# Moving the identity additions and the W2 remainder between engines in a quantised residual adapter stack

**Trace summary.** How to read it: one execution, slowest core, us unless ns; L and a number is a source line. 1 busy time by engine, 2 the same in 40 slices (tenths; PEclk the granted TensorE clock), 3 DMA queues, 4 the chain that set the end, 5 groups by cost and what they waited for, 6 DMA issues and landing times.

```text
span 512.8 us, 5602 instructions
## 1 busy us (share of the span) xinstructions
PE 467.8 (91%) x2160; PEld 396.8 (77%) x2160; DVE 378.2 (74%) x307; ACT 335.5 (65%) x279; POOL 71.0 (14%) x54
## 2 busy tenths in 40 slices
PE   1998569693998889999999999999999999999997
PEld 1976448382887678888888888888888888888885
DVE  5995298787747899999998995899589958500100
ACT  6877698693677859939974978297928983013001
POOL 1023421101202200023021101120032003100000
PEclk9999779887899999999999999999999999999999
DMA  8999892289237510583177107820583048302002
GB/s 278 375 336 252 186 237 47 43 235 343 32 125 240 184 31 2 185 333 61 42 293 228 17 0 266 276 36 1 208 305 66 0 148 297 54 0 83 0 1 82
DMA packets 27830, 76.01 MB, mean 148 GB/s; under 512 B 3232, under 2 KB 15776, under 8 KB 22816
## 3 DMA queue, kind: packets, MB, share of 16 engines
q1 hardware_dynamic: 16800, 66.81, 35.2%
q0 software_dynamic: 11008, 8.92, 12.3%
HBM read 56.84 MB, written 9.96 MB: 130 GB/s over the span
## 4 chain that ended last, share of the span: by engine, by line
PE 69%; DMA 8%; DVE 8%; issue 7%; ACT 6%; SPq 2%; POOL 1%; ACTq 0%; DVEq 0%
PE x2p L619 36%; PE acc L641 26%; DVE y L485 3%; DMA w1b<-w 2%; DMA w1b<-eye 2%; PE x2p L630 2%; ACT mask L366 2%; PE acc L594 2%; PE acc L651 1%; DMA rows<-own_rows 1%; PE acc L653 1%; DVE tq L466 1%; DVE tq L473 1%; ACT tq L351 1%; DVE y L493 1%
## 5 line engine op out<-in xcount | busy, mean ns | idle before, releaser
L619 PE MATMUL x2p<-xs,w1b 128*128 128x256 f32 x1024 | 231.9, 388 | 22.2 <-DMA w1b<-eye 15.6
L619 PEld LDWEIGHTS x2p<-xs,w1b 128*128 128x128 f32 x1024 | 199.1, 195 | 53.7 <-issue 11.1
L351 ACT ACTIVATE tq<-xs,magic,rdelta 128x2048 f32<-128x2048 f32 (+1 forms) x80 | 139.3, 1750 | 39.7 <-DMA xs<-x 30.9
L485 DVE COPY_PREDICATED y<-mask,tq 128x2048 f32<-128x2048 int16 (+1 forms) x70 | 142.7, 2038 | 8.2 <-ACT mask L366 7.1
L366 ACT ACTIVATE mask<-absx,negtop 128x2048 bf16<-128x2048 f32 (+1 forms) x70 | 115.6, 1651 | 2.5 <-DVE y L485 2.5
L466 DVE TENSOR_SCALAR tq<-tq,par 128x2048 f32<-128x2048 f32 (+1 forms) x80 | 85.4, 1076 | 28.6 <-ACT tq L351 28.6
L307 POOL DMA_DIRECT2D w1b<-eye x32 | 53.9, 1685 | 327.6 <-DMA w1b<-w 221.2
L641 PE MATMUL acc<-w2h,x2h 128*128 128x512 f32 x256 | 83.1, 404 | 9.1 <-ACT w2h L420 5.5
L641 PE MATMUL acc<-w2h,x2l 128*128 128x512 f32 x256 | 81.4, 397 | 0.0
L473 DVE TENSOR_SCALAR tq<-tq,ylow,yhigh 128x2048 f32<-128x2048 f32 (+1 forms) x70 | 79.3, 1133 | 0.0
L641 PE MATMUL acc<-w2l,x2h 128*128 128x512 f32 x256 | 77.1, 389 | 0.0
(11 more groups left out here) (59 smaller groups left out, 235.6 us busy)
## 6 DMA issues: line engine op xcount, KB each, us to landing
w1b<-w SPq DMA_DIRECT2D x32, 1024.0 KB, 6.6
xs<-x SPq DMA_DIRECT2D x7, 1024.0 KB, 7.3
out<-outb SPq DMA_DIRECT2D x14, 512.0 KB, 3.0
w1b<-w2n SPq DMA_DIRECT2D x4, 1024.0 KB, 11.2
w1b<-eye POOLq DMA_DIRECT2D x32, 128.0 KB, 4.1
ring<-w2t SPq DMA_DIRECT2D x6, 512.0 KB, 9.0
w2l<-ring POOLq DMA_DIRECT2D x6, 512.0 KB, 8.3
ua<-e_dram SPq DMA_DIRECT2D x16, 128.0 KB, 2.5
```

The lines of the kernel that those rows point to most:

```text
L351: nc.scalar.activation(tq[:, n % TQ, 0:width(n)], x_part(c), ACT.Identity, bias=magic[:, 0:1], scale=rdelta[:, g:g + 1]).then_inc(t_ready, 1)
L485: nc.vector.copy_predicated(y[:, 0:width(n)], mask[:, n % MK, 0:width(n)].bitcast(i16), tq[:, n % TQ, 0:width(n)]).then_inc(chosen, 1)
L619: last = nc.tensor.matmul(x2p[:, o // 2, o % 2 * T:(o % 2 + 1) * T], w1b[:, o, at:at + P], xs[:, slot, k, :], start=(o % 2 == 0 and k == 0 ...
```

**Timings so far.**

| what | before |
|---|---|
| time, median of three | 514.0 us |
| profiled execution: its own time | 514.54 us |
| profiled execution: span | 512.8 us |
| TensorE busy | 467.8 us (91%) |
| VectorE busy | 378.2 us (74%) |
| ScalarE busy | 335.5 us (65%) |
| TensorE busy in 40 to 60, 60 to 80, 120 to 140 us | 12.59, 14.98, 13.20 us |
| granted clock in the same windows | 0.91, 0.74, 0.74 |
| TensorE busy from 200 to 460 us | 260 us |
| VectorE, narrow chain 0 | 7.04 to 30.16 us |
| VectorE, narrow chain 1 | 30.09 to 69.27 us |
| VectorE, narrow chain 2 | 69.18 to 96.28 us |
| VectorE, narrow chain 3 | 96.19 to 124.97 us |

**Computes.**

```python
# x: (8, 256, 1024) f32, one adapter id a and one labeler id l for each batch
gi  = sum(|x|[..., None] <= thresholds)            # 8 groups
q   = (clip(round(x / d[gi]) + zp[gi], 0, 63) - zp[gi]) * d[gi]
x   = x + where(gi == 8, 0, q)                     # x1
x   = x + x @ W1[a].T                              # x2, W1[a] is 1024 x 1024
x   = x + x @ W2.T + 0.5 * (x @ A2[l]) @ B2.T      # x3, W2 shared by all batches
out = x + (x @ B3[a].T) @ A3[a].T                  # rank 16
```

**Patch.** For the first batch W1 is used without its identity, and TensorE adds the identity as eight products `eye x x1` into the same banks; the later batches keep the DMA. W2's identity is added by VectorE to each staged tile, and VectorE also subtracts the high part to give the remainder, so ScalarE's negated copy and the accumulating DMAs for W2 are gone. The narrow chains use half a slot each of `tq`, `mask` and `absx`, which gives six, four and two places in place of three, two and one. A table moves from the second half of `xs` slot 1 to `y`, and batch 1's x is loaded ahead of its store. The steps of the side tasks move.

```diff
-        gsb = flat(xs[:, 1, HALF:KT, :]).rearrange("p (a k r) -> p a k r", a=NA, k=KT)
+        gsb = y[:, CN:CH].rearrange("p (a k r) -> p a k r", a=NA, k=KT)
...
+        def units(n, slots):
+            return {n % (2 * slots)} if narrow(n) else {2 * (n % slots), 2 * (n % slots) + 1}
+        def last_user(n, slots):
+            return max((m for m in range(max(0, n - 2 * slots), n) if units(m, slots) & units(n, slots)), default=-1)
+        def place(t, n, slots):
+            if narrow(n):
+                u = n % (2 * slots)
+                return t[:, u // 2, u % 2 * CN:(u % 2 + 1) * CN]
+            return t[:, n % slots, :]
...
             for j in range(PAIRS):
                 sp.wait_ge(g_tiles, 2 * (j + 1))
                 load_w1(a0, j)
+                if j == PAIRS - 1:
+                    load_x(1)
                 load_w2(j)
             load_w2(PAIRS)
             sp.wait_ge(g_ready, 2)
             sp.dma_start(g_dram.rearrange("a p k r -> p a k r"), gsb).then_inc(g_out, 16)
-            sp.wait_ge(g_out, 16)
-            load_x(1)
-            load_v(a0, lab0)
             for h in range(EH):
                 sp.wait_ge(e_ready, 2 * EH)
                 sp.dma_start(e_dram.rearrange("(h a) r n -> h (a r) n", h=EH)[h], outb[:, h, :]).then_inc(e_out, 16)
+            sp.wait_ge(g_out, 16)
+            load_v(a0, lab0)
             for k in range(ST, KT):
                 load_w2(k)
             sp.wait_ge(e_out, 16 * EH)
-            sp.wait_ge(w2l_ready[0], w2l_count(ST))
+            await_remainder(sp, ST)
             load_u(a0)
...
-            for j in range(PAIRS):
-                w1_diagonal(0, j)
-                w2_diagonal(j)
-            for k in range(PAIRS, ST):
-                w2_diagonal(k)
-            for k in range(ST):
-                w2_remainder(k)
-            for k in range(ST, KT):
-                w2_diagonal(k)
-            for k in range(ST, KT):
-                w2_remainder(k)
             for b in range(1, B):
                 for j in range(PAIRS):
                     w1_diagonal(b, j)
...
-        ACT_G, ACT_E = 10, 12
-        ACT_W2 = (13, 13, 14, 14, 15, 25, 25, 26)
+        ACT_G, ACT_E = 10, (13, 13, 14, 14)
+        DVE_EYE = (12, 12, 13, 13, 14, 20, 21, 22)
+        ACT_W2 = (15, 16, 17, 18, 19, 23, 24, 25)
+        DVE_W2 = (16, 17, 18, 19, 20, 23, 24, 25)
...
-                if n >= TQ:
-                    act.wait_ge(chosen, n - TQ + 1)
+                if last_user(n, TQ) >= 0:
+                    act.wait_ge(chosen, last_user(n, TQ) + 1)
...
-                    act.wait_ge(w2_diag[k % ST], 16 * (k // ST + 1))
+                    act.wait_ge(w2_diag, k + 1)
                     nc.scalar.activation(w2h[:, k, :], stage[k % ST], ACT.Copy).then_inc(w2h_ready, 1)
-                    nc.scalar.activation(w2l[:, k, :], stage[k % ST], ACT.Copy, scale=-1.0).then_inc(w2n_ready, 1)
...
-                        if s == (G - 1 if at == G - 1 and b else at + 2):
+                        if s == (G - 1 if at == G - 1 else at + 2 if b else at + 3):
                             round_x2(b, h)
...
+                for k in range(KT):
+                    if n == DVE_W2[k]:
+                        dve.wait_ge(w2h_ready, k + 1)
+                        nc.vector.tensor_tensor(w2l[:, k, :], stage[k % ST], w2h[:, k, :].bitcast(f32),
+                                                ALU.subtract).then_inc(w2l_ready, 1)
+                    if n == DVE_EYE[k]:
+                        dve.wait_ge(stage_in[k % ST], 16 * (k // ST + 1))
+                        diag = stage[k % ST][:, k * P:(k + 1) * P]
+                        nc.vector.tensor_tensor(diag, diag, eye[:, :], ALU.add).then_inc(w2_diag, 1)
...
-                        pe.wait_ge(w1_ready[o // 2], 16 * (b + 1))
+                        if first:
+                            pe.wait_ge(w1_in[o // 2], 16)
+                        else:
+                            pe.wait_ge(w1_ready[o // 2], 16 * b)
...
+                    if first and o in parts:
+                        nc.tensor.matmul(x2p[:, o // 2, o % 2 * T:(o % 2 + 1) * T], eye[:, :], xs[:, slot, o, :],
+                                         start=(o % 2 == 0 and o in FRONT), stop=False, skip_group_check=True)
```

More of the change, by code:

```diff
@@ L39, in quantised_residual_adapter_stack @@
     STEPS = len(CHAINS) * G
+    NARROW = 4
+    CN = HALF * T
     DUP = 64
@@ L135, in quantised_residual_adapter_stack @@
         out_ready = sem("out_ready")
-        w2_diag = [sem(f"w2_diag{c}") for c in range(ST)]
-        w2n_ready = sem("w2n_ready")
+        w2_diag = sem("w2_diag")
         x2h_ready = sem("x2h_ready")
@@ L153, in quantised_residual_adapter_stack @@
         w2h_ready = sem("w2h_ready")
-        w2l_ready = [sem(f"w2l_ready{c}") for c in range(ST)]
+        w2l_ready = sem("w2l_ready")
         block = ctx.enter_context(nc.Block())
@@ L159, in group_of, with narrow, width, abs_part @@
             return G - 1 - n % G
-        def width(n):
-            b, lo, hi = CHAINS[n // G]
-            return (hi - lo) * T
+        def narrow(n):
+            return n // G < NARROW
+        def units(n, slots):
[7 more added lines that the diff above has]
+            return t[:, n % slots, :]
+        def width(c):
+            return CN if c < NARROW else CH
+        def abs_part(c):
+            return absx[:, c % 2 * CN:(c % 2 + 1) * CN] if c < NARROW else absx[:, :]
         def x_part(c):
@@ L171, in chain_after, with await_remainder @@
             return 2 * (b + 1) if b < 1 else b + 3
-        def w2l_count(k):
-            return 16 * (k // ST + 1)
+        def await_remainder(engine, k):
+            engine.wait_ge(w2l_ready, k + 1)
         def selections(n):
@@ L225, in load_w2 @@
                 if k >= ST:
-                    sp.wait_ge(w2l_ready[k % ST], w2l_count(k - ST))
+                    await_remainder(sp, k - ST)
                 sp.dma_start(stage[k % ST], w2t[k, :, :]).then_inc(stage_in[k % ST], 16)
@@ L291, in _ @@
             pool.wait_ge(b_in, 64)
[L293 to L302, removed]
             def w1_diagonal(b, j):
@@ L348, in multiple @@
                         act.wait_ge(x_in[b % 2], 16 * ((b + 1) // 2))
-                if n >= TQ:
-                    act.wait_ge(chosen, n - TQ + 1)
-                nc.scalar.activation(tq[:, n % TQ, 0:width(n)], x_part(c), ACT.Identity, bias=magic[:, 0:1],
+                if last_user(n, TQ) >= 0:
+                    act.wait_ge(chosen, last_user(n, TQ) + 1)
+                nc.scalar.activation(place(tq, n, TQ), x_part(c), ACT.Identity, bias=magic[:, 0:1],
                                      scale=rdelta[:, g:g + 1]).then_inc(t_ready, 1)
             def absolute(c):
-                act.wait_ge(y_cut, c)
-                nc.scalar.activation(absx[:, 0:width(G * c)], x_part(c), ACT.Abs).then_inc(abs_ready, 1)
+                if c > 1:
+                    act.wait_ge(y_cut, c - 1 if c < NARROW else c)
+                nc.scalar.activation(abs_part(c), x_part(c), ACT.Abs).then_inc(abs_ready, 1)
             def exceeds(n):
@@ L362, in exceeds @@
                         act.wait_ge(negtop_ready, 1)
-                    if n > MK:
-                        act.wait_ge(chosen, n - MK + 1)
+                    if last_user(n, MK) > 0:
+                        act.wait_ge(chosen, last_user(n, MK) + 1)
                     g = group_of(n)
-                    nc.scalar.activation(mask[:, n % MK, 0:width(n)], absx[:, 0:width(n)], ACT.Relu,
+                    nc.scalar.activation(place(mask, n, MK), abs_part(n // G), ACT.Relu,
                                          bias=negtop[:, g:g + 1], scale=1.0).then_inc(mask_ready, 1)
@@ L418, in tables @@
                         continue
-                    act.wait_ge(w2_diag[k % ST], 16 * (k // ST + 1))
+                    act.wait_ge(w2_diag, k + 1)
                     nc.scalar.activation(w2h[:, k, :], stage[k % ST], ACT.Copy).then_inc(w2h_ready, 1)
-                    nc.scalar.activation(w2l[:, k, :], stage[k % ST], ACT.Copy, scale=-1.0).then_inc(w2n_ready, 1)
                 for e in range(2 * EH):
-                    if n == ACT_E:
+                    if n == ACT_E[e]:
                         act.wait_ge(e_done, 2 * EH)
@@ L464, in value @@
                 dve.wait_ge(t_ready, n + 1)
-                v = tq[:, n % TQ, 0:width(n)]
+                v = place(tq, n, TQ)
                 nc.vector.tensor_scalar(v, v, -MAGIC, par[:, 1, g:g + 1], ALU.add, ALU.mult).then_inc(u_ready, 1)
@@ L477, in clamp @@
                         dve.wait_ge(x1_ready, n // G)
-                    nc.vector.tensor_scalar(y[:, 0:width(n)], v, ylow[:, g:g + 1], yhigh[:, g:g + 1],
+                    if n == G * NARROW:
+                        dve.wait_ge(g_out, 16)
+                    nc.vector.tensor_scalar(y[:, 0:width(n // G)], v, ylow[:, g:g + 1], yhigh[:, g:g + 1],
                                             ALU.max, ALU.min).then_inc(chosen, 1)
```

(20 more changed lines are left out.)

**After the run.** Faster: a run takes 3.1% less time than it did.

| | before | after |
|---|---|---|
| time, median | 514.27 us | 498.87 us |
| range, 4 runs each | 512.71 to 516.12 | 496.84 to 499.61 |
| ratio after / before, 95% interval | | 0.9693, 0.9649 to 0.9737 |
| profiled span | 512.8 us | 496.8 us |
| VectorE, narrow chain 1 closes at | 69.27 us | 53.45 us |

A chain's close is start plus duration of its addition into xs. The two spans differ by 16.0 us, and so do the closes of chain 4; from there on both kernels need the same time.

What follows compares the result with a forecast made beforehand. The prediction took VectorE's five chains to set the end: 14 us gained in chain 1, the lead shrinking to 2 or 3 in chain 2, then about 15 us gained by chain 4's close; 499 us, range 493 to 506.

Steps and rivals of the forecast that it cites:

- The change acts only ahead of 200 us, and what counts is when batch 2's x1 is complete: TensorE: never idle from 200 us on; before the change it started batch 2 at 188.4 us, straight after VectorE's addition.
- Chain 1 closes at 55 us, because the identity DMAs go and finer slots let ScalarE run ahead: VectorE's second narrow chain: 23 us plus five identity additions of 0.3 us, closing at 55 instead of 69.3 us, 14 gained.
- Chain 2 takes 38 us in place of 27, for remainders, identities and waits: VectorE's third narrow chain: six remainders of 1.23 us, three identities, about 4 us waiting; closes near 94, lead 2 or 3.
- W1 is ready near 110 us, with no remainder DMAs ahead and tile 5's remainder ready near 91: Batch 1's W1 load: W2 tile 5's remainder near 91 us instead of 103; before, TensorE started batch 1 only at 126.8.
- VectorE's five chains set the end; once W1 is ready near 110 us, chain 4 takes about 50 us and closes at 173: VectorE's last chain before batch 2: about 50 us instead of 63, closing at 173, a gain of about 15 us.
- the 122 that was forecast: VectorE's chain 3: pays two remainders but loses its 3 us of stalls, closing near 122 us.
- The identity products of the first batch cost 4 us and are hidden: TensorE, first batch: 16 identity passes at 0.25 us, 4 us, run while TensorE would wait anyway.

**Why the time was right and the cause was not.**

**The main cause.** The time fell from 514.3 to 498.9 us because ScalarE makes its copies of E's tables (for the rank-48 product) and of W2's tiles at other steps of its fixed order. With these steps alone taken over, and every identity and remainder left as a DMA, the kernel took 499.0 us (ratio 0.9715, 0.9692 to 0.9738). So the steps are enough for the whole gain; whether the moves between engines would have brought it at the old steps was not tried. The rest of the change cancels: with W1's and W2's identities and the remainders put back on DMA in the changed kernel it took 495.8 us, so the slots, loads and rounding bring about 3 us at the new steps, and the moves take 3 us back. The largest piece is tile 5: its copy stood behind the close of the third narrow chain and came at 96.0 us, although GpSimd had issued its identity at 72.6. The sync queue loads batch 1's W1 behind that tile's remainder (its low part), so TensorE began batch 1 at 126.8 us. With tiles 5 to 7 alone moved from steps 25, 25 and 26 to 23, 24 and 25, the copy came at 83.1 us, batch 1 at 115.0, and the time was 503.9 us: 9.2 us of the gain. The other steps (the copies of tiles 0 to 4 and E's tables spread over chains 1 and 2) brought the rest, 503.9 to 499.0 us; with them chain 1 closed at 52.8 us in place of 69.3.

**The change acts only ahead of 200 us, and what counts is when batch 2's x1 is complete.** Right. That x1 is the last of VectorE's five chains numbered 0 to 4. Chain 4 closed 16.0 us earlier (172.28 against 188.28) and the span is 16.0 us shorter; from batch 2's start to the end it is 324.4 us in both.

**Chain 1 closes at 55 us, because the identity DMAs go and finer slots let ScalarE run ahead.** The size was right, 53.45 us. Neither reason is needed. With W1's and W2's identities and the remainders all put back on DMA in the changed kernel, chain 1 closed at 52.87 us and the time was 495.8 us; with whole slots, and the first batch's rounding one step earlier, it closed at 53.76 us and the time was 494.0. ScalarE waited for those DMAs before because its copies stood early in its order, ahead of work that VectorE needed, as its timeline of the kernel before shows:

```profile
53.48 1.06 ACT L420 ACTIVATE w2h<-ring 128x1024 fp32r<-128x1024 f32 x1 [3.74 <-DMA ring<-eye]
...
58.19 1.06 ACT L420 ACTIVATE w2h<-ring 128x1024 fp32r<-128x1024 f32 x1 [2.70 <-DMA ring<-eye]
```

**Chain 2 takes 38 us in place of 27, for remainders, identities and waits.** Right: 37.4 us (53.36 to 90.76), though the terms that were named add up to 39. The remainders took 1.20 to 1.23 us each, and ScalarE's rounding behind W2's tiles cost VectorE 2.04 and 2.73 us. Chain 2 closed at 90.8, not 94, as it began earlier.

**W1 is ready near 110 us, with no remainder DMAs ahead and tile 5's remainder ready near 91.** The time was right: W1's identity landed at 109.8 us and TensorE began at 109.93. The release was taken near 91 us and came at 87.78; the DMA of the identity then took 10.62 us beside the loads of the other pairs of W1. That the remainders were off the DMA queue was not what did it: with all of them and the identities back on DMA at the new steps, tile 5's remainder landed at 83.35 us and batch 1 began at 108.4.

**VectorE's five chains set the end; once W1 is ready near 110 us, chain 4 takes about 50 us and closes at 173.** This step failed, and by luck its two errors cancelled. The prediction saw that chain 4 had been long before because batch 1 began late; it took 110 us to be early enough, and it was not. Chain 3 closed at 117.0 us, 5 us ahead of the 122 that was forecast, and chain 4 took 55.3 us, 5 us more than forecast. It was held by ScalarE, which evicts batch 0's result first and gets it only when TensorE is through the first part of batch 1 (eviction at 127.5 us; VectorE then waited 3.87 us). So the end still hangs on W1's readiness, and not on VectorE's load alone. Holding W1 back by about 10 us, with nothing else changed, gave 508.0 us; loading it as soon as its places were free gave 493.3 us, and there chain 3 did become the limit and chain 4 took the 50 us (116.96 to 166.75).

**The identity products of the first batch cost 4 us and are hidden.** Hidden is right: with this identity by DMA again the kernel took 497.9 us, no difference.

**What the prediction did not see: the moves have no net gain here.** The remainder of W2 on VectorE costs time: put back on ScalarE and DMA in the changed kernel it gave 492.6 us, 6.3 us less. VectorE reaches tile 5's subtraction only at its step 23 (86.57 us), while the DMA is issued right behind the copy, at 73.95 us. This holds at the new steps.

**What to carry to other kernels.**

Where each engine runs a fixed list, look first at where in the list the late task stands: an input ready at 79 us and used at 96 is a placement. Moving it two steps, and two later tiles by one each, was worth 9.2 us here, while three moves of work between engines had no net gain beside the new steps. To find what sets the end, delay and advance the suspected wait by itself and see whether the end follows; a chain that ends last can pass through an engine that only hands the delay on. The Trainium skill's page "Perfetto Trace Analysis", section "Optimization Strategy", tells to take the gaps of the limiting engine and trace what ends them; this case agrees, with TensorE's gap of 8.18 us leading back to a copy on ScalarE, an engine that was busy for 65% of the span.

**What the runs showed of the hardware.**

The pauses of TensorE cost more here than their length. The same 64 passes of batch 1 took 14.17 us with W1 loaded early, where no pause went before them, and 17.00 us in the kernel after, behind 7.79 us of waiting. A longer wait did not cost more: with W1 held back they took 16.07 us behind 18.07 us of waiting. The stretches of the kernel after from 109.9 us on (the third number from the end of a row is the granted clock) show why:

```profile
109.90:111.00 1.10, 1.07 (x3) 0.92 (x4) 1.10 (x3) 1.01 (x1) 0.94 (x1) 0.50 0.39 134
...
113.00:114.00 1.00, 1.00 (x4) 0.76 (x3) 0.97 (x2) 0.00 (x0) 0.07 (x1) 0.50 0.02 2
...
116.00:120.00 4.00, 4.00 (x20) 3.54 (x19) 4.00 (x4) 4.00 (x3) 2.15 (x1) 1.00 0.22 27
```

The granted clock is 0.50, the 1.2 GHz level, when the products begin again, and 1.00, the 2.4 GHz level, in 116 to 120 us. The Trainium skill's page "TensorE: Matmul & The Clock Gate", section "Part 1: The HAM clock gate (the "warmup" mystery)", says that an idle array is throttled to half and that activity releases it; the trace agrees, 0.50 behind the pause.

A small DMA took more than twice its usual time beside bulk loads. The identity of a pair of W1, 128 KB, has a median of 4.2 us over the kernel after, but took 10.62 us where it was issued at 99.18 us amid W1's loads, though GpSimd issued it on a queue of its own. The Trainium skill's page "DMA: Bandwidth & Descriptors", section "Issuing engines are not separate DMA queues", says that DMAs started by the sync and GpSimd engines run on the same 16 DMA engines and interleave; these 10.62 us agree with that.
